# Attention stage of a four-layer kernel: sums of 32 columns per head, 32x32 block transposes on VectorE, six of sixteen weighted strips put together from their neighbours

## The edit

- **conv** now makes 16 matmuls of 256 columns, each with a band of 32 output pixels: one head, one output row. The four heads of a unit lie on four groups of 32 columns of PE, so a unit's sums stand in PSUM as (head, pixel) on partitions and (strip, row, image, channel) in the columns. The denominators of L796 are laid out in the same way. The ring of PSUM banks has three units.
- **turn** is one VectorE instruction that transposes each 32x32 block of (pixel, channel) of `on` straight into `oTs`. The eight PE transposes and ScalarE's evacuation are gone.
- **strips**: the softmax takes one maximum per partition in place of one for each strip, so that strips that overlap agree in the rows they share. Ten strips (`TURNED`) are computed, POOL's seven (now 5, 7, 8, 9, 11, 13, 15) and 0, 1, 3 on DVE. The other six (`COPIED`: 2, 4, 6, 10, 12, 14) are put together: ScalarE copies the first 64 partitions of strip s + 1 to the last 64 of strip s (1024 columns a half, L718), and a DMA on SP's queue copies the last 64 partitions of strip s - 1 to the first 64 of strip s. Only ten strips of values are turned at the start.

```diff
-        BK_CV, BK_T, BK_O = 0, 4, 6
-        BK_V = (0, 2, 4, 4)
+        BK_O = 6
+        BK_CV = (4, 0, 2)
+        BK_V = (0, 2, 7)
+        TURNED = (0, 1, 3, 5, 7, 8, 9, 11, 13, 15)
+        COPIED = (2, 4, 6, 10, 12, 14)
...
+            def copied(s, hh):
+
+                u_made(eng, s + 1, hh)
+                if hh == 0:
+                    u_free(eng, s)
+                heads = slice(hh * HH, (hh + 1) * HH)
+                S.activation(ue[64:128, s % U_RING, heads, :], ue[0:64, (s + 1) % U_RING, heads, :],
+                             ACT.Copy).then_inc(u_up, 1)
...
-            for k in range(2):
-                eng.wait_ge(es_in, k + 1)
-                S.activation(es[:, :, 2 * k:2 * k + 2, :], es[:, :, 2 * k:2 * k + 2, :], ACT.Exp).then_inc(es_ready, 1)
+            eng.wait_ge(smax_ready, 1)
+            S.activation(es[:, :, :], simp[:, :, :], ACT.Exp, bias=smax[:, 0:1]).then_inc(es_ready, 1)
...
+                for e in (1, 0):
+                    u_made(eng, 2 * blk + e, hh)
+                    for r in range(2):
+                        for c in range(HH):
+                            ins = E.matmul(PS[32 * c:32 * c + 32, bank + e, r * BD:(r + 1) * BD],
+                                           taps[:, hh * HH + c, r, :], ue[:, (2 * blk + e) % U_RING, hh * HH + c, :],
+                                           start=True, stop=True, tile_position=(0, 32 * c))
...
-                for b in range(B):
-                    ins = E.transpose(PS[:, BK_T + b // 4, (b % 4) * P:(b % 4 + 1) * P], on[:, i % ON_RING, b, :], K["ident"])
-                ins.then_inc(oT_ps, 1)
...
+            def turn(i):
+
+                eng.wait_ge(on_ready, i + 1)
+                if i >= ON_RING:
+                    eng.wait_ge(wo_ps, i - ON_RING + 1)
+                V.transpose(oTs[:, i % ON_RING, :, :, :].rearrange("p x b w -> p (x b w)"),
+                            on[:, i % ON_RING, :, :, :].rearrange("p x b d -> p (x b d)")).then_inc(oTs_ready, 1)
...
-            weight(3)
+            V.tensor_tensor(*weighted(3, 0), ALU.mult).then_inc(u_dve, 1)
...
+                turn(i)
+                if i == 0:
+                    V.tensor_tensor(*weighted(3, 1), ALU.mult).then_inc(u_dve, 1)
...
+        def l0_sync(eng):
+
+            for j, s in enumerate(COPIED):
+                if j >= 2:
+                    low_landed(eng, COPIED[j - 2])
+                u_made(eng, s - 1, 1)
+                u_free(eng, s)
+                eng.dma_start(ue[0:64, s % U_RING, :, :].rearrange("p h n -> p (h n)"),
+                              ue[64:128, (s - 1) % U_RING, :, :].rearrange("p h n -> p (h n)")).then_inc(u_low[j % 2], 16)
```

More of the change, by code:

```diff
@@ L283, in program @@
         gn_rstd = sem("gn_rstd")
-        gb_ready = [sem(f"gb_ready{i}") for i in range(2)]
+        gb_ready = sem("gb_ready")
         xg_ready = {i: sem(f"xg_ready{i}") for i in range(1, 4)}
@@ L610, in program @@
         u_dve = sem("u_dve")
+        u_up = sem("u_up")
+        u_low = [sem(f"u_low{i}") for i in range(2)]
         u_pool = sem("u_pool")
@@ L618, in program, with weighted, low_landed, u_made @@
         x1_done = sem("x1_done")
-        POOL_STRIPS = (2, 5, 7, 9, 11, 13, 15)
-        U_BY = [(u_pool, 2 + 2 * sum(p < s for p in POOL_STRIPS)) if s in POOL_STRIPS else
-                (u_dve, 1 + sum(p not in POOL_STRIPS for p in range(2, s))) for s in range(STRIPS)]
+        POOL_STRIPS = (5, 7, 8, 9, 11, 13, 15)
         def strip(s):
             return s // HS, s % HS
-        def weighted(s, heads=slice(0, HEADS)):
+        def weighted(s, hh):
             hf, k = strip(s)
-            n = heads.stop - heads.start
-            e = eT[:, k, hf, :, heads].rearrange("p b h -> p h b").unsqueeze(3).broadcast_to([P, n, B, DH])
-            v = vT[:, s, :, :].rearrange("p q c -> p (q c)").rearrange("p (b d) -> p b d", d=DH)
+            heads = slice(hh * HH, (hh + 1) * HH)
+            e = eT[:, k, hf, :, heads].rearrange("p b h -> p h b").unsqueeze(3).broadcast_to([P, HH, B, DH])
+            v = vT[:, TURNED.index(s), :, :].rearrange("p q c -> p (q c)").rearrange("p (b d) -> p b d", d=DH)
             return (ue[:, s % U_RING, heads, :].rearrange("p h (b d) -> p h b d", d=DH), e,
-                    v.unsqueeze(1).broadcast_to([P, n, B, DH]))
+                    v.unsqueeze(1).broadcast_to([P, HH, B, DH]))
+        def low_landed(eng, s):
+            j = COPIED.index(s)
+            eng.wait_ge(u_low[j % 2], 16 * (j // 2 + 1))
+        def u_made(eng, s, hh):
+            if s < 2:
+                eng.wait_ge(u_first, hh + 1)
+            elif s == 3:
+                eng.wait_ge(u_dve, hh + 1)
+            elif s in POOL_STRIPS:
+                eng.wait_ge(u_pool, 2 * POOL_STRIPS.index(s) + hh + 1)
+            else:
+                eng.wait_ge(u_up, 2 * COPIED.index(s) + hh + 1)
+                low_landed(eng, s)
         def u_free(eng, s):
@@ L762, in values_turned @@
                 eng.wait_ge(sim_ready, 2)
-                if k == 3:
-                    eng.wait_ge(vT_ready, 3)
-                for i in range(4):
-                    s = 4 * k + i
+                for i, s in enumerate(TURNED[4 * k:4 * k + 4]):
                     for q in range(QUADS):
@@ L859, in l0_pe @@
                     project(i - 1)
-                turn(i)
         def last_project(eng):
@@ L865, in last_project @@
             eng.wait_ge(oTs_ready, UNITS)
-            o4 = oTs[:, (UNITS - 1) % ON_RING, :, :].rearrange("p (g two) n -> p g two n", two=2)
+            o4 = oTs[:, (UNITS - 1) % ON_RING, :, :, :].rearrange("p x (g two) w -> p g two x w", two=2)
             for b2 in range(2):
```

176 lines of the change are left out of this document (74 added, 102 removed).

## The computation

```python
kv = jnp.einsum('cd,bdxy->bcxy', w_kv, x)
k, v = (kv[:, :DIM_HEAD], kv[:, DIM_HEAD:])
sim = jnp.einsum('hld,bdxy->bhlxy', queries * scale, k)
sim_u = _unfold(sim, mask_value, H, W) + rel_pos_bias      # 3x3 window
attn = jax.nn.softmax(sim_u, axis=3)
out = jnp.einsum('bhljxy,bdjxy->blhdxy', attn, _unfold(v, 0.0, H, W))
out = jnp.einsum('oc,blcxy->bloxy', w_out, out)            # 256 -> 64 channels
```

## Where the time went without the edit

| | us |
|---|---|
| median of 3 runs | 210.68 (210.12 to 211.93) |
| the profiled execution, own time | 211.96 |
| its span on the slowest core, core 0 | 210.2 |
| spans of the other cores | 206.0 to 208.8 |
| PE busy | 182.4 (87%) |
| DVE busy | 153.6 (73%) |
| ACT busy | 101.6 (48%) |
| POOL busy | 92.5 (44%) |

### Its profile

How to read it: one execution, slowest core, us unless ns; L and a number is a source line. 1 busy time by engine, 2 the same in 40 slices (tenths; PEclk the granted TensorE clock), 3 DMA queues, 4 the chain that set the end, 5 groups by cost and what they waited for, 6 DMA issues and landing times. The chain is left out here.

```text
span 210.2 us, 3149 instructions; the slowest of 8 cores (206.0 to 210.2 us)
## 1 busy us (share of the span) xinstructions
PE 182.4 (87%) x1229; PEld 107.4 (51%) x1229; DVE 153.6 (73%) x233; ACT 101.6 (48%) x164; POOL 92.5 (44%) x52
## 2 busy tenths in 40 slices
PE   2599999999999999999999998986646565999994
PEld 0056576556556566567754652354323333545572
DVE  2266699989897895545675339999999999983611
ACT  2002873336866124463422769987574745911320
POOL 1000009999999952011100180277666676720000
PEclk9999999999999999999999999999999999999999
DMA  6990000000000000000002001410000000000002
GB/s 187 251 294 22 0 0 3 2 0 3 2 0 3 0 0 0 3 0 3 0 5 100 0 0 25 100 28 0 0 2 0 0 3 2 0 0 0 0 3 50
DMA packets 2495, 5.73 MB, mean 27 GB/s; under 512 B 432, under 2 KB 944, under 8 KB 2480
## 3 DMA queue, kind: packets, MB, share of 16 engines
q1 hardware_dynamic: 2320, 5.39, 9.1%
q10 hardware_dynamic: 160, 0.13, 0.2%
HBM read 4.47 MB, written 0.26 MB: 23 GB/s over the span
## 5 line engine op out<-in xcount | busy, mean ns | idle before, releaser
L663 POOL TENSOR_TENSOR ue<-eT,vT 128x1024 f32<-128x1024 f32 x14 | 39.4, 2849 | 29.6 <-DVE ue L928 29.6
L1659 POOL TENSOR_TENSOR hc<-hS,cs 128x1024 f32<-128x1024 f32 (+1 forms) x17 | 35.6, 2097 | 23.0 <-ACT cs L1581 10.5
L1649 DVE TENSOR_TENSOR_SCAN hS<-da,PS 128x1024 f32<-128x1024 f32 x16 | 36.6, 2286 | 1.5
L820 PE MATMUL PS<-ue,taps 128*64 128x256 f32 x256 | 31.2, 386 | 0.0
L713 ACT ACTIVATE oTs<-PS 128x1024 f32<-128x1024 f32 x16 | 16.4, 1025 | 29.6 <-PE PS L833 29.6
L1456 PE MATMUL PS<-cst,hc 128*128 128x128 f32 x104 | 14.2, 279 | 15.5 <-POOL hc L1659 15.5
L908 DVE TENSOR_TENSOR on<-PS,rdT 128x1024 f32<-128x1024 f32 x16 | 19.5, 1222 | 9.0 <-PE PS L820 7.0
L1581 ACT ACTIVATE cs<-PS 128x1024 f32<-128x1024 f32 x15 | 15.3, 1023 | 14.4 <-PE PS L1450 14.4
L1456 PEld LDWEIGHTS PS<-cst,hc 128*128 128x128 f32 x104 | 11.2, 140 | 21.5 <-POOL hc L1659 21.5
L820 PEld LDWEIGHTS PS<-ue,taps 128*64 128x64 f32 x256 | 17.0, 136 | 9.6 <-issue 2.5
L833 PEld LDWEIGHTS PS<-cst,on 128*128 128x128 f32 x128 | 13.8, 140 | 12.6 <-issue 12.6
(11 more groups left out here) (316 smaller groups left out, 297.0 us busy)
## 6 DMA issues: line engine op xcount, KB each, us to landing
x<-in_x SPq DMA_DIRECT2D x4, 512.0 KB, 7.2
cst<-in_consts SPq DMA_DIRECT2D x1, 512.0 KB, 11.6
rope<-in_rope SPq DMA_DIRECT2D x1, 512.0 KB, 3.4
pb<-in_pack_b SPq DMA_DIRECT2D x1, 414.0 KB, 10.9
sel<-in_select SPq DMA_DIRECT2D x1, 288.0 KB, 11.8
taps<-in_band SPq DMA_DIRECT2D x1, 256.0 KB, 9.7
stack<-xhi SPq DMA_DIRECT2D x4, 64.0 KB, 2.0
stack<-xmid SPq DMA_DIRECT2D x4, 64.0 KB, 2.0
```

Source lines behind the costliest of these rows:

```text
L663: G.tensor_tensor(*weighted(s, slice(hh * HH, (hh + 1) * HH)), ALU.mult).then_inc(u_pool, 1)
L820: ins = E.matmul(PS[64 * e:64 * e + 64, BK_CV + 2 * (i % 2) + h // 2, (h % 2) * BD:(h % 2 + 1) * BD], taps[:, hh * HH + h, :, :], ue[:, (2 ...
L1649: V.tensor_tensor_scan(hS[:, n % RING, :], da[:, n % RING, :], banks(b_bank(n)), 0.0, ALU.mult, ALU.add).then_inc(scan_done, 1)
L1659: G.tensor_tensor(hc[:, n % HC_RING, a], hS[:, n % RING, a], cs[:, n % CS_RING, a], ALU.mult).then_inc(hc_done, 1)
```

## A guess before measuring

PE bounded the attention stage before, at 3.76 us a unit; DVE would after. DVE's queue put the group norm's small matmul at 89.2 in place of 98.39, 9.2 us less: 210.68 - 9.2 = 201.5 us, forecast 199.5 to 203.

## Timing with the edit

New time over old: 0.9551, so faster.

The changed kernel takes **201.59 us** (median of 4 runs, 200.24 to 202.54) and the one before, on the same chip, 210.88 (4 runs, 210.12 to 211.93): a ratio of 0.9551, 95% interval 0.9482 to 0.9621. The forecast was 201.5. The profiled execution took 201.48 us, with a span of 199.6 on core 3, which is read here.

A forecast was written before the change was run, and what follows sets the result against it.

The forecast's parts named there:

- DVE's block of two units: Attention stage, DVE: two units at 4.78 us, `added` 0.60 and `inverse` 0.58 make 5.96 us, or 2.98 a unit.
- second half of strip 3, with its wait, to the next start: Stage start, DVE behind `turn(0)`: the half meets POOL, so DVE waits 0.9 us and is done at 37.3.
- the stretch: From DVE's first weighted strip (26.59 us in the old timeline) to the second group norm's small matmul, forecast at 89.2.
- DVE becomes the bound by a hair: Attention stage: DVE at 2.98 us a unit, PE's 2.9 just under that.
- The four column groups run together: `conv` on PE: groups side by side, 1.92 us; the rival of groups in pairs gave 3.6, 221 us, chance 0.03.
- the scan's: Rival price of DVE's transpose: 2.20 us in place of 1.14, 16 times, +17.0, 218.5 us; chance 0.09.
- it doesn't meet POOL: Against the port lock rival: transpose and POOL's halves wait for each other, 11 us, 212.5; chance 0.08 with in-between transpose prices.
- Seven weighted strips leave DVE, 20.0 us.: Attention stage, DVE: seven weighted strips, 20.0 us, leave it, which is how it has room for 16 transposes.
- The transfer of a half lands after 3.4 us and is hidden.: Copied strips: strip 2, issued at 31.2, lands at 34.6, needed at about 37; at 11.6 us `normal(2)` is 3.4 late.
- The clock stays at 1.00.: Attention stage: granted clock 1.00, the full 2.4 GHz level; a fall from it would mean the forecast is wrong.
- ACT's copies take 1.2 us.: ACT: twelve copies of 1024 columns at 1.2 us each, two in a block of 6 us, hidden.
- The sum.: DVE's queue added up in time order: `normal(2)` 40.3, units end 84.4, last `added` 86.6, small matmul 89.2 us.

The follow-up runs named there:

- dve_plus: Changed kernel plus a 256-column multiply on DVE behind every transpose, 16 in all: 209.14 us, ratio 0.9941 to the kernel before.
- turn_plus: Changed kernel plus a 256-column block transpose on DVE behind every transpose: 206.99 and 206.26 us, against 209.98 for the kernel before.
- pe_plus: Changed kernel with 4 of the 16 `conv` matmuls in each unit's second part repeated on PE: 203.87 us, ratio 0.9657 to the kernel before.
- all_strips: Changed kernel without copied strips; DVE weights all nine that POOL doesn't have: 219.19 us, ratio 1.0423 to the kernel before.
- the stats pair: Four statistics calls cut from 512 columns to 64, in the changed kernel (199.21 us) and in the kernel before (210.33 us).
- after: The changed kernel itself, as profiled and timed: 201.59 us, ratio 0.9551 to the kernel before.
- recip_strip3_pool: recip_act with both halves of strip 3 weighted ahead of `normal(0)` and POOL held back until they are done: 199.46 us, ratio 0.9465.
- recip_act: Changed kernel with the reciprocals moved from DVE to ScalarE, computed all at once as exp(-ln): 197.92 us, ratio 0.9438 to the kernel before.
- recip_act_warm: recip_act with unit 14's window sums of one strip made three times over on PE: 198.3 us, ratio 0.9438 to the kernel before.
- recip_strip3: recip_act with both halves of strip 3 weighted one behind the other ahead of `normal(0)`: 198.33 us, ratio 0.9451 to the kernel before.
- stats_short: Changed kernel with the four group norm statistics calls among the units cut from 512 columns to 64: 199.21 us, ratio 0.9522 to the kernel before.

## Looking back

### Why the prediction was right, step by step

Times are counted from the first weighted strip, since this execution began 1.7 us earlier.

| step | predicted | measured |
|---|---|---|
| PE's unit, `conv` and `project` | 1.92 + 0.96 = 2.9 | 1.86 + 1.01 = 2.87 |
| transpose to the next instruction | 1.14 | 1.17 (flat 1.245 long) |
| DVE's block of two units | 5.96 | 5.96 |
| denominators (L796, now L820) | no change from 2.06 | 2.05 |
| `normal(0)` starts | 6.3 | 31.27 - 24.91 = 6.36 |
| second half of strip 3, with its wait, to the next start | 1.14 + 0.9 | 35.44 - 33.70 = 1.74 |
| `normal(2)` starts | 13.7 | 38.40 - 24.91 = 13.5 |
| from `normal(2)` to the last statistics (L963) | 44.1 | 82.50 - 38.40 = 44.1 |
| from there to the last `added` | 86.6 - 84.4 = 2.2 | 84.45 - 82.50 = 1.95 |
| last `added` starts | 60.0 | 84.45 - 24.91 = 59.5 |
| statistics, start to next `normal` | 2.97 | 71.05 - 68.08 = 2.97 |
| the stretch | 62.6 | 62.20 |

**Right.** DVE becomes the bound by a hair: `normal` waited for PE for 0.2 us in 16 units, and extra work costs most of its length on DVE (dve_plus, turn_plus) and a third or less on PE (pe_plus). The four column groups run together, so `conv` has 32 passes in 1.93 us. The transpose has the price of a plain instruction of 1024 columns, not the scan's, and it doesn't meet POOL. The strips that leave DVE are what makes room, as all_strips shows from the other side, where they stay and the kernel is slower than before. Work that had slack before lies on the path now (the stats pair). That the forecast of 201.5 met 201.59 to 0.1 us is luck: the stretch moved by 9.6 us, not by 9.2, and single runs scatter by 2 us.

**Missed, in steps.**
- *Seven weighted strips leave DVE, 20.0 us.* Six do. The seven L897 of the earlier trace rows include strip 3 (31.14 in the earlier trace rows), which DVE still weights, so 20.0 - 2.28 = 17.7 us leave. It entered no term of the sum, which lists strip 3 by itself.
- *The transfer of a half lands after 3.4 us and is hidden.* The trace of after has, for the six:

```profile
DMA to landing us min/median/max: 4.1/4.5/6.4
```

  The first was issued at 29.57 and PE could go on at 34.71, 5.1 us later, after a wait of 1.12. It cost nothing in after, since DVE was later still; recip_strip3_pool shows what a later one costs. The prediction looked for the need at about 37, where DVE would take `conv(2)`; PE itself stood ready for the half at 33.6. The lower of the two ends that the prediction kept, 3.4 and 11.6, was the near one, but "hidden" was right for DVE's path alone and not for PE.
- *The clock stays at 1.00.* It fell to 0.93 in the second part, with one `conv` of 3.52 us after PE's wait of 2.99. The prediction had named a fall as a sign of being wrong. The sign came on six of eight cores and cost nothing, since `normal(15)` took up the late sums 1.3 us after they were done, and the two cores without a fall have the same stretch.
- *ACT's copies take 1.2 us.* They took 1.05, with no effect.
- *The sum.* It was 0.4 too long: 0.2 by `normal(2)`, mostly the second half of strip 3, nothing in the 14 units behind it, and 0.25 between the last statistics and the last `added`, less 0.05 at the end. Of the 0.25, some 0.15 is a slip: 84.4 + 1.94 + 0.1 is 86.4, not 86.6.

**Expectations of my own that fell in the experiments.** dve_plus was to cost 5.3 us and cost 7.5 to 8.4, beside POOL's strips; turn_plus was to cost 5.7 and cost 4.9. recip_act's gain of 3.8 lies between its theory (2.5 to 3) and its rival (4.4), nearer the rival, as PE's lead lasted. all_strips cost 18.6 in the stretch, where up to 18 was expected. recip_act_warm, recip_strip3 and recip_strip3_pool won nothing. That the late transfer is what bounds recip_strip3_pool is read from its waits; no kernel with an earlier or an undisturbed transfer was run to show it.

### What to carry to other kernels

When two engines are near each other (45.2 and 38.7 us of 45.2 here), work moved from the first to the second paid here only because room was made on the second at the same time: each half of this change alone gained nothing or lost 4%, and both together gained 4.5%. Write out the new bound's queue instruction by instruction, as its small ones (reciprocals and statistics, 3.8 and 1.9 us here) are now the next thing to remove; the statistics had been free before. And before trimming a wait at the start, look at which wait lies right under it, and at what an earlier result will start: here most likely a transfer that got in the way.

### What the runs showed of the hardware

- A 32x32 block transpose on VectorE of 128x1024 four-byte values took 1.245 us, one of 128x256 0.402 us, with a spread of 2 ns, beside a busy GpSimd and without it.
- A multiply by a constant of 128x256 values, SBUF to SBUF, took 0.25 us undisturbed and up to 1.58 us beside GpSimd's strips. A two-input multiply of 1024 columns took up to 3.00 us where 1.22 is plain.
- 16 matmuls of 256 columns on four column groups of 32 took 1.86 us to the next matmul's start, 8 on two groups 1.77: twice the matmuls in nearly the same time.
- In one profile PE waited for 2.99 to 3.00 us on all eight cores. Slow matmuls followed on six (on core 3 a `conv` of 3.52 us for 1.93) and none on two. After waits of 1.80 to 2.29 us in recip_strip3_pool they followed on two cores of eight, after waits of 1.12 to 1.14 us in stats_short on none.
- A DMA of 64 partitions x 8 KB from SBUF to SBUF landed after 4.1 to 6.4 us. With a second one issued 2.3 us behind it PE could go on 5.8 to 6.3 us after the issue, else 4.9 to 5.4.
